# Writing out a six-pass batch loop on all five engines, and moving one normalisation on ScalarE

## The chip, the cores and the metric

The kernel runs on one NeuronCore of a Trainium2 chip. Its five engines run programs of their own and meet only at semaphores: TensorE (PE; its weight loads are listed apart as PEld), VectorE (DVE), ScalarE (ACT), GpSimd (POOL) and SyncE (SP), which issues most of the DMAs. The metric is the device time of one execution in microseconds (us), lower is better. Under 1% either way is no difference that this work calls one.

## The reference

One transformer block over `x` of shape (8, 512, 256): 8 batches of 512 tokens with 256 channels.

```python
h = _layernorm(x) * (1 + ca) + sa                    # ca, sa, ... : per batch, from silu(c) @ wmod
x = x + ga * attn(h)                                 # 16 heads of 16, T5 relative bias, causal softmax
h = _layernorm(x) * (1 + cb) + sb                    # this is h2 below
x = x + gb * moe(h)                                  # 8 experts, top 2, LoRA, silu(h1) * h3
```

## The kernel before, in words

The program has two parts: attention for all eight batches, and then the experts. The change touches the first part alone. Batches are numbered 0 to 7 here.

Each engine has a function `body(kind, b)` that does its share of one batch in `STEPS` = 16 steps, one for each head, and `each_batch` (L152) calls it: once as "first" for batch 0, then in a loop of the hardware (`Fori`) for batches 1 to 6 as "loop", then once as "last" for batch 7, and once as "end", which has only what is left over after batch 7.
One step of head i goes round four engines. PE makes the scores (`scores`, L490) of the next head in the PSUM banks `s_bank`. DVE adds the bias and takes the maximum (`add_bias`, L933), in four pieces of 512, 384, 128 and 256 columns. ACT takes the exponential (`exps`, L655, into `probs`). PE transposes the probabilities of two heads earlier (`transposes`, L511, into `t_bank`), DVE and ACT copy them out (`copy_transposed`, L942 and L664, into `probs_t`), and every fourth head PE multiplies them by the values (`values`, L527, into `y_bank`), which ACT copies to `y_un` (`copy_sums`, L673). In this document a step of a batch runs from the start of DVE's 512-column L933 of its head to that of the next head.

Between these, the other work of a batch is hung on the steps by hand (`AUX_MID`, `AUX_END`): the projections `q`, `k`, `q1`, `k1`, `v0`, `v1` of the batch or of the next one (ACT writes `part_hi`, L632, DVE `part_lo`, L802; SP sends both to memory and brings them back as `q_st` and `k_st`, L318 to L327), and, a batch late, the output projection, the second layer norm and the router of the batch before ("POST"). Batch 0 has no such late work, and batch 7 has no projections for a next batch.

For the second layer norm of the batch before, DVE takes the statistics of `x1` at the end of step 9 (L735, L740), POOL makes `rstd` and `shift` of them (L985 to L1042), and ACT writes `x1 * rstd + shift` to `rows` in four instructions (L706) at `NORM_STEP` = 10. POOL multiplies and adds the modulation (L1045, L1047) and raises `h2_done`, which PE's transposes of h2 (`h2T0`, L456) await in step 13. On ACT the four instructions stand in step 10 between `exps(..., (1,))` and `copy_sums`:

```python
if i == NORM_STEP and kind in ("loop", "last"):
    act.wait_ge(shift_step, 2 * b)
    for tt in range(TT):
        ins = nc.scalar.activation(rows[:, tt, 0:C], x1[:, tt, :], ACT.Identity, ...)
    ins.then_inc(normed[1], 1)
if part and part[2] == len(PV_PARTS) - 1:
    copy_sums(kind, b, i, *part[:2])
```

After a batch, POOL scatters its tokens' rows to the experts' lists in eight indirect DMAs (L1062), and only then turns to the first layer norm of the batch after next (`normalise`, L985 to L996), which PE's `hT0` (L426) awaits in step 5.

Of the kernel before, what the change touches and what calls it, by code (L numbers as in the profile page):

```python
# [31 lines left out]
ACT = mybir.ActivationFunctionType  # L32
# [3 lines left out]
B, T, C = 8, 512, 256  # L36
# [3 lines left out]
TT = T // P  # L40
# [48 lines left out]
NORM_STEP = 10  # L89
# [39 lines left out]
def turn_of(kind, b, name):  # L129

    names = AUX_PRO if kind == "pro" else tasks(kind)
    return start_turn(kind, b) + names.index(name)

def transposed_head(kind, b, i):

    if i >= LAG:
        return None if kind == "end" else (b, i - LAG)
    return None if kind == "first" else (b - 1, H - LAG + i)

def values_part(kind, b, i):

    if i not in PV_AT:
        return None
    back, g, part = PV_AT[i]
    if (back and kind == "first") or (not back and kind == "end"):
        return None
    return b - back, g, part

def each_batch(eng, body):  # L152

    body("first", 0)
    with eng.Fori(1, B - 1) as b:
        body("loop", b)
    body("last", B - 1)
    body("end", B)
# [21 lines left out]
def attention(nc, sem, x, w_attn, b_qk, b_v, w_proj, b_proj, bias_table, onehot, wg, cT, wmod, line_d, qk_d, low_all,  # L180
              low_d, pad_d, rows_d, mod_d, out, k):

    with ExitStack() as ctx:
        def sb(name, shape, dt=F32):
            return ctx.enter_context(nc.sbuf_tensor(name, shape, dt))
# [15 lines left out]
        shift = sb("shift", [P, TT])  # L201
        rstd = [sb(f"rstd{i}", [P, TT]) for i in range(2)]
# [6 lines left out]
        rows = sb("rows", [P, TT, ROW])  # L209
        h2 = rows[:, :, 0:C]  # L210
        x1 = sb("x1", [P, TT, C])
# [67 lines left out]
        stats_done, mv_done, var_done, rstd_done, normed = (  # L279
            [sem(f"{n}{i}") for i in range(2)] for n in ("stats_done", "mv_done", "var_done", "rstd_done", "normed"))  # L280
        shift_step = sem("shift_step")
# [7 lines left out]
        def nth_part(kind, b, name):  # L289

            return 1 if kind == "pro" else 2 * b + (2 if name[1:] else 3)
# [15 lines left out]
        def _(sp):  # L307
# [81 lines left out]
            def body(kind, b):  # L389
# [7 lines left out]
                for i in range(STEPS):  # L397
# [7 lines left out]
                    if i == 9 and kind != "first":  # L405
                        keep_x1(b - 1)

            each_batch(sp, body)
            sp.wait_ge(x1_kept, 16 * (B + 1))

        @block.tensor
        def _(pe):
# [192 lines left out]
                    for name in step_tasks(kind, i, [AUX_END]):  # L605
                        task(kind, b, name)

            each_batch(pe, body)

        @block.scalar  # L610
        def _(act):
            def task(kind, b, name):
                turn = turn_of(kind, b, name)
                bb = 0 if kind == "pro" else b + 1 if name in AHEAD else b - 1 if name in POST else b
                if name == "pos":
                    act.wait_ge(gap_done, bb + 1)
                    nc.scalar.activation(gexp[:], gap[:], ACT.Exp).then_inc(exp_done, 1)
                if name not in ("hT0", "hT1", "q", "q1", "k", "k1", "v0", "v1", "yT0", "yT1", "h2T0", "h2T1"):
                    return
                act.wait_ge(aux_ready, turn + 1)  # L620
                m = 1 if name[1:] == "1" else 0
                if name[:2] == "hT":
                    kc = int(name[-1])
                    act.wait_ge(mod_b_set, bb + 1)
                    nc.scalar.activation(h_t[:, kc, :], aux[:, :], ACT.Identity, bias=mod_b[:, 0, kc:kc + 1],
                                         scale=mod_b[:, 1, kc:kc + 1]).then_inc(aux_free, 1)
                elif name[0] in "qk":
                    i = 0 if name[0] == "q" else 1
                    if kind != "pro":

                        act.wait_ge(stored[i], 32 * (nth_part(kind, b, name) - 1))
                    nc.scalar.activation(part_hi[i][:], aux[:, :], ACT.Identity, bias=k.bqk[:, 2 * i + m:2 * i + m + 1]  # L632
                                         ).then_inc(hi_done, 1)
                elif name[0] == "v":
                    if kind == "first":
                        act.wait_ge(cleared, 4)
                    nc.scalar.copy(v_sb[m][:, :, :, 0:D], aux[:, :].rearrange("p (t h d) -> p t h d", t=TT, d=D)
                                   ).then_inc(aux_free, 1)
                elif name[:2] == "yT":
                    nc.scalar.copy(y_t[:, int(name[-1]), :], aux[:, :]).then_inc(aux_free, 1)  # L640
                elif name[:3] == "h2T":
                    nc.scalar.copy(h2_t[:, int(name[-1]), :], aux[:, :]).then_inc(aux_free, 1)
# [50 lines left out]
            def body(kind, b):  # L693
                for i in range(STEPS):
                    turned, part = transposed_head(kind, b, i), values_part(kind, b, i - 1)
                    if kind != "end":
                        exps(kind, b, i, (0,))
                    if turned:
                        copy_transposed(kind, *turned, 1)
                    if kind != "end":  # L700
                        exps(kind, b, i, (1,))
                    if i == NORM_STEP and kind in ("loop", "last"):

                        act.wait_ge(shift_step, 2 * b)
                        for tt in range(TT):
                            ins = nc.scalar.activation(rows[:, tt, 0:C], x1[:, tt, :], ACT.Identity, bias=shift[:, tt:tt + 1],  # L706
                                                       scale=rstd[1][:, tt:tt + 1])
                        ins.then_inc(normed[1], 1)
                    if part and part[2] == len(PV_PARTS) - 1:
                        copy_sums(kind, b, i, *part[:2])  # L710
                    for name in reads_of(kind, i, 0):
                        task(kind, b, name)
                    for name in reads_of(kind, i, 1):
                        if name in LONG:
                            task(kind, b, name)
                    if turned:
                        copy_transposed(kind, *turned, 2)
                    if kind != "end":
                        exps(kind, b, i, (2,))
                    for name in reads_of(kind, i, 1):  # L720
                        if name not in LONG:
                            task(kind, b, name)

            each_batch(act, body)

        @block.vector
        def _(dve):
# [111 lines left out]
            for tt in range(TT):  # L839
                ins = v.bn_stats(stats0[:, tt, :], xin[:, tt, :])  # L840
            ins.then_inc(x0_step, 1)
            dve.wait_ge(x0_step, 1)
            for tt in range(TT):
                ins = v.bn_aggr(mv0[:, tt, :], stats0[:, tt, :])
# [7 lines left out]
            for tt in range(TT):  # L852
                ins = v.tensor_scalar(xin[:, tt, :], xin[:, tt, :], mv0[:, tt, 0:1], rstd0[:, tt, :], ALU.subtract, ALU.mult)
# [36 lines left out]
            for n in range(2):  # L890
                ins = v.tensor_copy(mod_rows[:, 2 * n:2 * n + 2, :], row_ps[n][0:B, :].rearrange("b (n c) -> b n c", n=2))
# [80 lines left out]
                            modulate(B)  # L972
                            modulate_end(B)

            each_batch(dve, body)

        @block.gpsimd
        def _(pool):
# [116 lines left out]
                else:  # L1095
                    after(kind, b)

            each_batch(pool, body)
def experts(nc, sem, w_all, low_d, b13_all, b2, rows_d, pad_d, out, k):

    with ExitStack() as ctx:
# [460 lines left out]
```

## Time and profile before

| | |
|---|---|
| time, median of 3 runs (us) | 1069.49 (1063.67 to 1073.67) |
| time of the profiled execution (us) | 1069.73 |
| its span, first to last instruction (us) | 1067.4 |
| mean granted clock of TensorE | 0.934 of full speed |
| busy: PE, PEld, DVE, ACT, POOL (share of the span) | 86%, 69%, 63%, 58%, 37% |
| batch 0 begins, batch 1 begins, batch 7 begins (us) | 46.1, 109.8, 576.6 |

The profiled execution took 0.24 us more than the median, and 2.3 us of its time lie outside the span. The last row gives the start of DVE's first L933 of the batch, from the timeline. Attention ends near 700 us, so the six batches of the loop are 44% of the span. Busy shares are means over two parts with different limits and say little here; the timeline and the waits say more.

### The profile page before, as it was taken

Reading aid. Unit: us, or ns where it says so; the run is one execution under the profiler, and the core shown is the slowest. Engines: PE = TensorE matmul, PEld = TensorE weight load, DVE = VectorE, ACT = ScalarE, POOL = GpSimd, SP = SyncE. Lnnn points to the kernel's source line nnn. Section 1 sums busy time; section 2 is a strip of 40 time slices with the busy share of each in tenths; the row PEclk is TensorE's granted clock in tenths of the full one; section 3 lists DMA queues with packets and bytes.
Section 4 is the critical chain, followed back from the end, with each engine's and each line's share of the span. In section 5 each row is a group of like instructions: output and inputs, shape, how many; then the busy total and the mean of one; then the engine's idle time right before and its main releaser. Section 6 shows DMA issues by size and latency. Waiting matters only on the chain. (4 is left out here: it accounts for less than half of the span.)

```text
span 1067.4 us, 22586 instructions
## 1 busy us (share of the span) xinstructions
PE 913.2 (86%) x6666; PEld 733.6 (69%) x6666; DVE 669.2 (63%) x2123; ACT 616.6 (58%) x1413; POOL 395.4 (37%) x402
## 2 busy tenths in 40 slices
PE   6587898898888988988989986318999999999996
PEld 3264576576665656655756754217999999999996
DVE  3686676676766766766867764234566566566553
ACT  2287567667666865865767772014555555555553
POOL 1043301501502421421322023224577666677555
PEclk9899898899999998999999999558999999999999
DMA  7788746746746844845944714178578658676443
GB/s 222 136 184 214 196 99 119 196 97 129 199 105 135 194 102 115 195 105 128 202 113 119 175 55 115 45 210 279 130 187 207 151 149 223 138 179 141 92 86 62
DMA packets 98048, 158.13 MB, mean 148 GB/s; under 512 B 12916, under 2 KB 58741, under 8 KB 97070
## 3 DMA queue, kind: packets, MB, share of 16 engines
q1 hardware_dynamic: 80862, 124.13, 48.4%
q0 software_dynamic: 17104, 33.10, 13.1%
q8 instruction: 28, 0.46, 0.2%
q14 instruction: 54, 0.44, 0.2%
HBM read 104.23 MB, written 65.76 MB: 159 GB/s over the span
## 5 line engine op out<-in xcount | busy, mean ns | idle before, releaser
L655 ACT ACTIVATE probs<-s_bank,neg_max 128x512 f32<-128x512 f32 (+3 forms) x512 | 255.7, 540 | 129.5 <-DVE neg_max L933 127.6
L933 DVE CUSTOM_DVE_ANT_0 s_bank<-s_bank,bias_w 128x512 f32<-128x512 f32 (+3 forms) x512 | 241.0, 512 | 36.5 <-issue 20.1
L511 PE MATMUL t_bank<-ident,probs 128*128 128x128 f32 x1280 | 218.1, 287 | 28.8 <-DVE probs_t L942 24.0
L490 PE MATMUL s_bank<-k_st,q_st 128*128 128x512 f32 (+3 forms) x512 | 177.7, 390 | 23.7 <-DMA k_st<-qk_d 11.8
L511 PEld LDWEIGHTS t_bank<-ident,probs 128*128 128x128 f32 x1280 | 150.7, 147 | 64.6 <-DVE probs_t L942 36.9
L1282 PE MATMUL h_bank<-x_hi,w_hi 128*128 128x256 f32 x560 | 158.8, 284 | 1.5 <-DVE x_lo L1403 1.5
L1282 PE MATMUL h_bank<-x_lo,w_hi 128*128 128x256 f32 x560 | 159.4, 285 | 0.0
L1282 PE MATMUL h_bank<-x_hi,w_lo 128*128 128x256 f32 x560 | 158.8, 284 | 0.0
L664 ACT COPY probs_t<-t_bank 128x512 f32<-128x512 f32 (+1 forms) x256 | 123.8, 484 | 55.6 <-PE t_bank L511 55.4
L490 PEld LDWEIGHTS s_bank<-k_st,q_st 128*128 128x128 f32 x512 | 92.4, 201 | 69.1 <-ACT probs L655 37.1
L1472 POOL DMA_INDIRECT out_x<-y_sb,goal x70 | 110.3, 1576 | 39.5 <-issue 20.9
L527 PE MATMUL y_bank<-probs_t,v_sb 128*32 128x512 f32 (+3 forms) x1024 | 97.3, 479 | 19.3 <-ACT y_un L673 19.3
L1354 ACT ACTIVATE silu<-h_bank,b 128x256 f32<-128x256 f32 x140 | 66.6, 476 | 76.2 <-PE h_bank L1282 74.0
L942 DVE COPY probs_t<-t_bank 128x512 f32<-128x512 f32 x128 | 88.1, 688 | 34.2 <-PE t_bank L511 34.2
L1282 PEld LDWEIGHTS h_bank<-x_hi,w_hi 128*128 128x128 f32 x560 | 106.8, 191 | 1.9 <-issue 1.9
L1282 PEld LDWEIGHTS h_bank<-x_lo,w_hi 128*128 128x128 f32 x560 | 106.2, 190 | 1.3
L1282 PEld LDWEIGHTS h_bank<-x_hi,w_lo 128*128 128x128 f32 x560 | 106.6, 190 | 0.0
L985 POOL TENSOR_SCALAR var<-mv 128x4 f32<-128x4 f32 x15 | 3.5, 235 | 245.1 <-DVE mv L740 245.1
L1344 ACT CAST g_hi<-h_bank 128x256 fp32r<-128x256 f32 x140 | 52.2, 373 | 65.5 <-DVE h_bank L1418 64.4
L1418 DVE SCALAR_TENSOR_TENSOR h_bank<-h_bank,b,silu 128x256 f32<-128x256 f32 x140 | 68.7, 490 | 29.1 <-ACT silu L1354 23.8
L1295 PE MATMUL yb<-w_hi,g_hi 128*128 128x256 f32 x280 | 82.9, 296 | 0.0
L1414 DVE TENSOR_TENSOR g_lo<-h_bank,g_hi 128x256 fp32r<-128x256 f32 x140 | 58.9, 421 | 33.8 <-ACT g_hi L1344 33.8
(186 smaller groups left out, 1633.8 us busy)
## 6 DMA issues: line engine op xcount, KB each, us to landing
q_st<-qk_d SPq DMA_DIRECT2D x128, 128.0 KB, 4.5
k_st<-qk_d SPq DMA_DIRECT2D x128, 128.0 KB, 4.5
rows_d<-pad_d SPq DMA_DIRECT2D x24, 521.0 KB, 6.5
raw<-in_w_all SPq DMA_DIRECT2D x48, 256.0 KB, 3.2
tile_m<-rows_d SPq DMA_DIRECT2D x35, 265.0 KB, 3.4
tile_x<-rows_d SPq DMA_DIRECT2D x36, 256.0 KB, 3.4
qk_d<-part_hi SPq DMA_DIRECT2D x32, 256.0 KB, 4.2
qk_d<-part_lo SPq DMA_DIRECT2D x32, 256.0 KB, 4.5
```

The lines of the kernel that those rows point to most:

```text
L490: mm = pe.matmul(s_bank[n % 4][:, col:col + w], q_st[m][:, hl, j * P:(j + 1) * P], k_st[m][:, hl // 2, 0:w], start=True, stop=True)
L511: mm = pe.transpose(t_bank[n % 2][:, col:col + P], probs[h % 4][:, src:src + P], k.ident[:])
L527: mm = pe.matmul(y_bank[32 * hq:32 * hq + 32, st * P:T], v_sb[m][:, st, h % HH, :], probs_t[:, h % 8, PT_AT[st]:PT_AT[st] + w], start=(st ...
L655: nc.scalar.activation(probs[i % 4][:, P_AT[j]:P_AT[j] + w], s_bank[(3 * i + slot) % 4][:, col:col + w], ACT.Exp, bias=neg_max[:, i % 4, j ...
L664: nc.scalar.copy(probs_t[:, h % 8, at:at + w], t_bank[(3 * h + slot) % 2][:, 0:w]).then_inc(pt_act, 1)
L933: v.tensor_tensor_reduce(s, s, k.bias_w[:, i, T - w:T], -1.0, BIG, ALU.add, ALU.min, neg_max[:, i % 4, j:j + 1]).then_inc(biased, 1)
L942: v.tensor_copy(probs_t[:, h % 8, at:at + w], t_bank[(3 * h + slot) % 2][:, 0:w]).then_inc(pt_dve, 1)
L1282: mm = pe.matmul(h_bank[m][:, which * FT:(which + 1) * FT], w[:, 2 * which + kc, m * P:(m + 1) * P], xs[:, kc, :], start=(q == 0), stop=(q ...
L1295: mm = pe.matmul(yb[u][:, 0:C], gs[:, m, u * P:(u + 1) * P], w[:, 4 + m // 2, (m % 2) * C:(m % 2 + 1) * C], start=(m == 0 and q == 0), sto ...
L1354: nc.scalar.activation(silu[:, m, :], h_bank[m][:, 0:FT], ACT.Silu, bias=b13[:, 0, e, m:m + 1]).then_inc(silu_ready, 1)
L1418: v.scalar_tensor_tensor(out=h_bank[m][:, 0:FT], in0=h_bank[m][:, FT:2 * FT], scalar=b13[:, 1, e, m:m + 1], in1=silu[:, m, :], op0=ALU.add ...
L1472: g.indirect_dma_start(out, bass.IndirectOffsetOnAxis(ap=goal[:, u:u + 1].bitcast(U32), axis=0), y_sb[:, u, :], None, compute_op=ALU.add). ...
```

## The change

`each_batch` becomes `written_out`: on each of the five engines the six loop passes are written one after the other as straight code, with constant counts and addresses. And on ACT the four normalising instructions of L706, with their wait, move from the middle of step 10 to its end, behind `copy_sums`, the task of the step (`k`), the second copy of the transposed probabilities and the last exponential, and so directly ahead of the first exponential of step 11.

```diff
-def each_batch(eng, body):
+def written_out(body):
 
     body("first", 0)
-    with eng.Fori(1, B - 1) as b:
+    for b in range(1, B - 1):
         body("loop", b)
     body("last", B - 1)
     body("end", B)
...
                     if kind != "end":
                         exps(kind, b, i, (1,))
-                    if i == NORM_STEP and kind in ("loop", "last"):
-
-                        act.wait_ge(shift_step, 2 * b)
-                        for tt in range(TT):
-                            ins = nc.scalar.activation(rows[:, tt, 0:C], x1[:, tt, :], ACT.Identity, bias=shift[:, tt:tt + 1],
-                                                       scale=rstd[1][:, tt:tt + 1])
-                        ins.then_inc(normed[1], 1)
                     if part and part[2] == len(PV_PARTS) - 1:
                         copy_sums(kind, b, i, *part[:2])
...
                     for name in reads_of(kind, i, 1):
                         if name not in LONG:
                             task(kind, b, name)
-
-            each_batch(act, body)
+                    if i == NORM_STEP and kind in ("loop", "last"):
+
+                        act.wait_ge(shift_step, 2 * b)
+                        for tt in range(TT):
+                            ins = nc.scalar.activation(rows[:, tt, 0:C], x1[:, tt, :], ACT.Identity, bias=shift[:, tt:tt + 1],
+                                                       scale=rstd[1][:, tt:tt + 1])
+                        ins.then_inc(normed[1], 1)
+
+            written_out(body)
```

The other four engines have the same replacement of `each_batch(engine, body)` by `written_out(body)`.

## Rows read from the trace of the kernel before

**Rows 1.** Waits of the whole span: engine line waited for: us, times, longest us

```profile
DVE s_bank L933 <- issue: 20.1, 5, 4.2
...
PE y_bank L527 <- ACT y_un L673: 19.3, 7, 2.8
...
PE s_bank L490 <- issue: 7.1, 1, 7.1
```

**Rows 2.** Source line L155, the jump: ns min/median/max, first and last start us

```profile
L155 PEldq COMPARE_BRANCH  x6: 76/208/226, 185.8 to 574.7; - x6
...
L155 DVEq COMPARE_BRANCH  x6: 60/68/72, 187.5 to 576.4; - x6
```

**Rows 3.** Timeline of DVE, behind the first jump: start, us, instruction, [idle before]

```profile
191.63 0.70 DVE L933 CUSTOM_DVE_ANT_0 s_bank<-s_bank,bias_w 128x512 f32<-128x512 f32 x1 [4.00 <-issue]
```

**Rows 4.** Windows: step 15 of batches 1, 5, 6; step 1 of batches 2, 3

```profile
core 0: us, PE busy (x) PEld busy (x) DVE busy (x) ACT busy (x) POOL busy (x), PEclk, DMA share, GB/s
183.66:191.63 7.97, 6.12 (x37) 3.67 (x36) 3.79 (x21) 2.73 (x7) 2.60 (x4) 1.00 0.30 99
...
495.56:503.48 7.92, 6.12 (x37) 3.67 (x36) 3.79 (x20) 2.73 (x7) 2.63 (x4) 1.00 0.31 101
572.53:576.63 4.10, 4.08 (x33) 2.98 (x33) 3.79 (x21) 2.73 (x7) 0.01 (x1) 1.00 0.02 4
195.86:201.86 6.00, 5.98 (x35) 4.02 (x28) 3.12 (x12) 3.81 (x8) 2.82 (x3) 0.73 0.89 302
273.91:278.62 4.71, 4.59 (x34) 3.02 (x27) 3.12 (x11) 3.70 (x8) 2.76 (x3) 0.97 0.87 326
```

**Rows 5.** Windows: steps 2 to 9 of batch 1 and of batch 3

```profile
122.23:158.56 36.33, 35.02 (x262) 25.77 (x261) 28.07 (x99) 25.18 (x56) 6.18 (x7) 1.00 0.58 118
278.62:314.93 36.31, 35.00 (x262) 25.80 (x261) 28.06 (x98) 25.17 (x56) 6.31 (x7) 1.00 0.59 123
```

**Rows 6.** Timeline of batch 3: POOL's normalise of x, and PE's hT0

```profile
284.22 4.84 POOL L996 TENSOR_SCALAR xin<-xin,mv,rstd 128x256 f32<-128x256 f32 x4 [0.18 <-POOL rstd L988]
...
293.76 0.65 PE L426 MATMUL aux<-ident,xin 128*128 128x128 f32 x4
```

**Rows 7.** Timeline of steps 10 to 12 of batch 3

```profile
317.78 2.06 ACT L706 ACTIVATE rows<-x,shift,rstd 128x256 f32<-128x256 f32 x4
319.74 0.57 ACT L673 COPY y_un<-y_bank 128x512 f32<-128x512 f32 x1
...
320.36 1.07 PE L527 MATMUL y_bank<-probs_t,v_sb 128*32 128x512 f32 x8 [2.77 <-ACT y_un L673]
...
321.04 0.50 ACT L655 ACTIVATE probs<-s_bank,neg_max 128x256 f32<-128x256 f32 x1
...
322.38 0.69 ACT L655 ACTIVATE probs<-s_bank,neg_max 128x512 f32<-128x512 f32 x1 [0.85 <-DVE neg_max L933]
...
322.97 0.58 ACT L664 COPY probs_t<-t_bank 128x512 f32<-128x512 f32 x1
...
323.60 0.66 PE L511 MATMUL t_bank<-ident,probs 128*128 128x128 f32 x4
...
324.56 0.69 DVE L942 COPY probs_t<-t_bank 128x512 f32<-128x512 f32 x1
```

**Rows 8.** Windows: steps 10 to 13 of batches 3, 5, 6 and 7

```profile
314.93:329.45 14.52, 10.94 (x86) 6.84 (x85) 10.85 (x42) 12.03 (x27) 6.17 (x7) 1.00 0.81 180
...
470.76:487.23 16.47, 13.42 (x86) 8.28 (x85) 11.22 (x42) 12.03 (x27) 6.17 (x7) 0.79 0.84 172
548.99:564.21 15.22, 12.17 (x86) 7.49 (x85) 11.06 (x40) 12.04 (x27) 6.17 (x7) 0.89 0.81 182
617.09:632.48 15.39, 11.40 (x84) 7.39 (x84) 10.43 (x39) 11.36 (x26) 6.17 (x7) 0.89 0.26 72
```

**Rows 9.** Windows: step 14 of batch 3 and of batch 4

```profile
329.45:337.77 8.32, 7.51 (x62) 5.88 (x59) 5.29 (x32) 5.56 (x14) 0.00 (x0) 1.00 0.68 90
...
406.33:417.34 11.01, 10.20 (x61) 7.78 (x59) 5.29 (x32) 5.56 (x14) 0.00 (x0) 0.70 0.47 62
```

More of the change, by code:

```diff
@@ L406, in body @@
                         keep_x1(b - 1)
-            each_batch(sp, body)
+            written_out(body)
             sp.wait_ge(x1_kept, 16 * (B + 1))
@@ L606, in body @@
                         task(kind, b, name)
-            each_batch(pe, body)
+            written_out(body)
         @block.scalar
@@ L722, in body @@
                             task(kind, b, name)
-            each_batch(act, body)
+                    if i == NORM_STEP and kind in ("loop", "last"):
[4 more added lines that the diff above has]
+                        ins.then_inc(normed[1], 1)
+            written_out(body)
         @block.vector
@@ L973, in body @@
                             modulate_end(B)
-            each_batch(dve, body)
+            written_out(body)
         @block.gpsimd
@@ L1096, in body @@
                     after(kind, b)
-            each_batch(pool, body)
+            written_out(body)
 def experts(nc, sem, w_all, low_d, b13_all, b2, rows_d, pad_d, out, k):
```

## The prediction

> **What bounds the kernel now.** Attention goes round PE, DVE and ACT in lock step, so I looked for time in which all three stand still at one place, and for what ends it. I read the waits first. Two entries there are large and repeat once for each batch: DVE idles 20.1 us in five pieces ahead of L933 with "issue" as the cause, which means that nothing the profile knows was awaited; and PE idles 19.3 us in seven pieces of up to 2.8 us until ACT has copied `y_un` [rows 1]. These are the two places that the edits touch. Then the source line of the jump tells where the "issue" pieces lie. DVE jumps back near 187.5 us, and its next instruction starts at 191.63 after 4.00 us of idling [rows 2, 3]. The jumps themselves are short records: 68 ns on DVE, 208 ns on PE. Last, windows cut exactly at step borders turn both into differences between steps with the same work, with TensorE's clock beside each.
>
> **The jump.** Step 15 holds the same instructions in batches 1 to 6 (DVE busy 3.79 us in each), but batches 1 to 5 end with a jump to the loop's start and batch 6 runs on into the code of batch 7. The step takes 7.97 us in batch 1, 7.92 in batch 5 and 4.10 in batch 6 [rows 4]. With the first and last of five for all, the jump costs 5 x (7.945 - 4.10) = 19.2 us, which agrees with the 20.1 us of DVE's waits less what a step without a jump would idle. As straight code all six are like batch 6: 19.2 us.
>
> While DVE stands, PE stands too, and TensorE's granted clock falls. In batch 2 step 1 then takes 6.00 us at a mean granted clock of 0.73 (it lies at 1.2 GHz for a part of the step and at 2.4 for the rest), where batch 3 takes 4.71 at 0.97 [rows 4]. Without the standstill that goes: 1.3 us.
>
> Here a rule is to be weighed. DVE's rows show 4.0 us at the jump, and PE's next to nothing [rows 2, 3]. The Trainium skill ("Runtime: NRT & Kernel Launch", section "Instruction fetch mechanics") says that a taken branch waits for a fetch if its target is outside a window of two pages, and gives most engines room for 512 instructions. DVE has some 205 records in steps 1 to 15 [rows 4, 5, 8, 9]; with as many again for registers and waits, by that figure its body would fit, the jump would be free, and the 19.2 us would belong to something that straight code keeps (a rival below). The row at 4.10 us speaks against that: the same stretch without the jump has no gap.
>
> **Constant counts.** The register instructions that compute the counts go away on every engine. I cost this at nothing: they run in the sequencer ahead of engines that wait for one another. The cover is the slack of the sequencers, and it holds in the rows: step 15 of batch 6 has computed counts and, at a clock of 1.00, PE is busy 4.08 of its 4.10 us. From below, a gain of the 0.02 us that PE idles there, over 96 steps, would be 2 us; from above, nothing speaks for a loss.
>
> **Straight code has to be fetched.** Six copies replace one, so every engine reads new instructions through the whole of attention. The nearest rows are those of batch 1, which is the first pass through the loop's code, and of batch 3, which is a repeat: steps 2 to 9 take 36.33 and 36.31 us [rows 5]. I take nothing; the other end is in the rivals.
>
> **What comes late once the jump is free.** POOL is not held by DVE's jump: it scatters batch 2's rows for a fixed time while the others stand. Without the standstill, step 0 of the next batch comes 3.85 us sooner for everyone but POOL. Its normalise of x ends at 284.22 + 4.84 = 289.06, and PE's hT0 starts at 293.76 [rows 6]: 4.7 us to spare, of which 3.85 go. It still fits, by 0.85 us at worst; if it didn't, each us would cost 5. On SP nothing is moved past anything: its own order stays.
>
> **The moved normalisation.** In batch 3, the only loop batch with the clock at 1.00 throughout, ACT begins L706 at 317.78 and `copy_sums` follows at 319.74, so the block holds ACT for 1.96 us. PE idles 2.77 us for `y_un` and begins `values` at 320.36 [rows 7]. The change lets `copy_sums`, `part_hi` of `k`, the second copy and the last exponential go 1.96 us sooner: the exponential at 319.08 instead of 321.04. The block now stands behind it, from 319.58 to 321.54, and the first exponential of step 11 comes at 321.54 instead of 322.38. ACT had idled 0.85 us there, so of the 1.96 us only 0.85 are earned there. What hangs on it: ACT's copy of `t_bank` 0.59 us later (322.13 instead of 322.97), PE's next transposes 0.63 after that (322.76 to 323.42 instead of 323.60 to 324.26), and DVE's copy of them, at 323.46 instead of 324.56 [rows 7]. So 1.1 us per loop batch reach DVE, which is busy through these steps and sets their pace. The bounds: 0.85 (ACT never catches up) and 1.96 (it all does). In batch 7 there is no `k` behind the block, DVE has run ahead, and I take the whole 1.96. Sum: 6 x 1.1 + 1.96 = 8.6 us; bounds 7.1 and 13.7.
>
> The wait for `shift_step` moves with the block. Behind it on ACT is now the first exponential of step 11, for which DVE, PE and all else wait. But the block ran without a wait at 317.78 and will be called 1.8 us later, so that wait is covered. POOL's L1045 and L1047 start 1.8 us later, and PE's transposes of h2 are three steps off; I cost that at nothing.
>
> **The clock behind the normalisation.** Steps 10 to 13 take 14.52 us at clock 1.00 (batch 3), 16.47 at 0.79 (batch 5) and 15.22 at 0.89 (batch 6); batches 1, 2 and 4 are like batch 6 [rows 8]. So falls of the clock cost 1.95 + 4 x 0.70 = 4.75 us in the loop. They follow PE's 2.77 us of idling, of which the change leaves about 0.8. But batch 3 has the same idling and no fall, so it isn't a sure thing: I take two thirds, 3.2 us, with bounds of 0 and 4.75. Step 14 shows such a fall too (11.01 against 8.32 us, [rows 9]); neither edit removes its cause, and its 2.7 us serve as a bound alone.
>
> **The sum.** 19.2 + 1.3 + 8.6 + 3.2 = 32.3 us. 1069.7 - 32.3 = 1037.4 for an execution like the profiled one, which is 0.24 us above the median: 1037 us.
>
> **Rivals.**
>
> *All of it is earned.* ACT catches up, no clock falls are left, and step 14's goes as well: 19.2 + 1.3 + 13.7 + 4.75 + 2.7 = 41.7, 1028 us. For it: the first exponential's 0.85 us of idling isn't ACT's only one. Against: DVE has little left to run faster.
>
> *The block only changes its victim.* The 1.96 us come back in step 11, as everything waits for that exponential, and the falls of the clock stay: 19.2 + 1.3, 1049 us. For it: ACT is busy 12.03 of 14.52 us in these steps, its densest [rows 8]. Against: the 0.85 us of idling.
>
> *The 4 us are not the jump's.* Something else holds DVE there, which straight code keeps, and with it the fall of the clock: 8.6 + 3.2 = 11.8 us, 1058. For it: PE jumps freely [rows 2]. Against: batch 6. This is what the Trainium skill's figure above ("Runtime: NRT & Kernel Launch", "Instruction fetch mechanics") would make of the change.
>
> *Another wait takes the standstill's place.* PE's single 7.1 us at L490 [rows 1] stand ahead of the first scores of batch 1, where the loop begins; were such a wait behind each jump, the 19.2 us would be lost but for little: 1057. Against: batch 6 again, which runs into batch 7 without one.
>
> *Slower: refilling stalls straight code.* The place is any block of new instructions that isn't there when the engine before it is done, and the price that of DVE's refetch, 4.0 us [rows 3]. The gain is used up at 32.3 / 4.0 = 8 such stalls; with two in each of the six batches, 12 x 4.0 - 32.3 = 16 us are lost: 1085. For it: all five engines fetch at once, beside data. Against: batch 1 in rows 5, and no "issue" wait of DVE but the five.
>
> **How the numbers follow.** Chances: forecast 0.60; all earned 0.12; victim changed 0.14; not the jump 0.05; another wait 0.04; refilling 0.05. The range leaves out the last three (0.14): from 1028, less 3 us for a spread of runs of 1064 to 1074, so 1025, to 1049. Faster by over 1% (under 1058.8 us; 1% is about what a measurement of this kernel can tell from no change) are the first three and half of the next two: 0.91; within 1% 0.04; slower 0.05.
>
> **What would show it.** L155 gone; no "issue" wait of 4 us at DVE's L933; step 15 at 4.1 us in all six; PE's wait for `y_un` under 1 us each; steps 10 to 13 near 13.4 us at clock 1.00; L426 not waiting for POOL. I'd be wrong if "issue" waits turn up inside steps, if ACT's first exponential of step 11 comes as late as before, or if the clock falls elsewhere.

## The result, and the profile after

| | before | after |
|---|---|---|
| time, median of 4 runs each (us) | 1068.74 (1063.67 to 1073.67) | 1042.03 (1035.21 to 1042.44) |
| ratio after / before | | 0.9735 [0.9674, 0.9796] |
| profiled execution, its span (us) | 1069.73, 1067.4 | 1042.0, 1040.3 |
| mean granted clock of TensorE | 0.934 | 0.952 |
| batch 1 begins, batch 7's step 15 begins (us) | 109.81, 640.79 | 109.76, 611.28 |
| from there to the end of the span (us) | 426.6 | 429.0 |

The change made the kernel faster by 26.7 us; 32 were forecast. The spans differ by 27.1 us, and a cut at two borders tells where: from batch 1's first L933 to batch 7's step 15 the time fell from 531.0 to 501.5 us (29.5 us), ahead of that nothing moved, and behind it 2.4 us were lost. The moved block is L720 now; all other line numbers are those of before.

The waits come first here too (engine line waited for: us, times, longest us). Kernel after:

```profile
POOL mod_b L1001 <- DMA rows_d<-rows,slot_b: 27.7, 4, 7.4
...
PE s_bank L490 <- issue: 7.6, 3, 6.9
...
PE y_bank L527 <- ACT y_un L673: 5.5, 7, 0.8
...
PE aux L426 <- POOL xin L996: 4.4, 4, 1.7
```

The five "issue" waits of DVE are gone, and PE's wait for `y_un` has shrunk from 19.3 to 5.5 us, 0.8 at most [rows 1]. The single long "issue" at L490 is where it was. The first and the last line are the news: POOL now waits up to 7.4 us until its scatter has landed (3.8 at most before), and PE waits for POOL's normalised x, which it never did before.

Windows at step borders, as in [rows 4, 5, 8, 9] (window, its length, then busy us of each engine, TensorE's mean clock, share of the DMA engines, GB/s): step 15 of batches 1 and 6; step 1 of batches 2 and 3; steps 2 to 9 of batches 1 and 3; steps 10 to 13 of batches 3 and 7; step 14 of batches 3 and 4; step 6 of batches 3 and 2. Kernel after:

```profile
181.64:185.56 3.92, 3.84 (x30) 2.70 (x30) 3.75 (x21) 2.74 (x7) 0.00 (x0) 1.00 0.14 4
...
543.96:547.88 3.92, 3.83 (x30) 2.70 (x30) 3.75 (x21) 2.74 (x7) 0.00 (x0) 1.00 0.02 4
189.79:194.50 4.71, 3.90 (x23) 2.65 (x21) 3.12 (x11) 3.71 (x8) 3.59 (x4) 1.00 0.81 286
261.19:265.91 4.72, 3.92 (x23) 2.68 (x23) 3.13 (x12) 3.71 (x8) 3.74 (x4) 1.00 0.88 298
122.60:159.71 37.11, 35.04 (x262) 25.80 (x261) 28.02 (x98) 25.33 (x56) 6.33 (x7) 1.00 0.62 120
265.91:303.42 37.51, 35.18 (x262) 25.72 (x261) 28.12 (x99) 25.22 (x56) 8.33 (x10) 1.00 0.56 143
303.42:317.02 13.60, 11.36 (x86) 6.91 (x85) 10.96 (x42) 11.84 (x27) 6.18 (x7) 1.00 0.78 177
...
588.35:601.37 13.02, 10.17 (x84) 6.74 (x84) 10.35 (x39) 11.26 (x26) 6.18 (x7) 1.00 0.30 80
317.02:325.34 8.32, 7.51 (x62) 5.91 (x59) 5.25 (x32) 5.58 (x14) 0.00 (x0) 1.00 0.83 124
389.72:399.63 9.91, 9.09 (x62) 6.61 (x59) 5.35 (x31) 5.58 (x14) 0.00 (x0) 0.83 0.74 108
278.70:285.13 6.43, 5.24 (x43) 4.55 (x42) 3.31 (x12) 4.85 (x11) 3.46 (x3) 1.00 1.08 158
...
207.31:212.47 5.16, 5.05 (x43) 4.54 (x42) 3.20 (x12) 4.84 (x11) 2.09 (x2) 1.00 1.09 145
```

Step 15 is 3.91 or 3.92 us in all six batches, with or without a jump there before. Steps 10 to 13 are 13.60 or 13.61 in every loop batch, at clock 1.00, where they ran from 14.52 to 16.47. Step 6 of batch 3, however, takes 6.43 us where batch 2's takes 5.16. Summed over batches 1 to 7, and with the step lengths of the whole trace:

| steps | before (us) less after | forecast |
|---|---|---|
| 15 | 20.5 | 19.2 |
| 1 | 1.7 | 1.3 |
| 10 to 13 | 12.5 | 8.6 + 3.2 |
| 14 | 1.1 | 0 |
| 2 | 0.2 | 0 |
| 6 | -3.9 | 0 |
| 0, 5, 7, 8, 9 together | -2.7 | 0 |
| sum | 29.5 (by the cut above) | 32.3 |
| behind batch 7's step 15 | -2.4 | 0 |

The timeline of steps 10 to 12 of batch 3 answers [rows 7] (start, us, instruction, idle before). Kernel after:

```profile
306.24 0.59 ACT L673 COPY y_un<-y_bank 128x512 f32<-128x512 f32 x1
...
306.96 1.07 PE L527 MATMUL y_bank<-probs_t,v_sb 128*32 128x512 f32 x8 [0.79 <-ACT y_un L673]
...
307.54 0.52 ACT L655 ACTIVATE probs<-s_bank,neg_max 128x256 f32<-128x256 f32 x1
307.90 2.10 ACT L720 ACTIVATE rows<-x,shift,rstd 128x256 f32<-128x256 f32 x4
...
309.87 0.71 ACT L655 ACTIVATE probs<-s_bank,neg_max 128x512 f32<-128x512 f32 x1
...
311.20 0.63 PE L511 MATMUL t_bank<-ident,probs 128*128 128x128 f32 x4
...
311.93 0.69 DVE L942 COPY probs_t<-t_bank 128x512 f32<-128x512 f32 x1 [0.72 <-PE t_bank L511]
```

The block runs without a wait and straight into step 11's first exponential. Counted from the start of step 10, that exponential comes at 6.45 us (7.45 before) and DVE's copy at 8.51 (9.63 before): the forecast of 1.1 us at DVE was 1.12.

What went wrong is in the timeline of POOL and SP between the scatter of batch 2 and batch 3's `hT0`, to be held against [rows 6]. Kernel after, and below it the same place in the kernel before:

```profile
264.13 3.74 SPq L327 DMA_DIRECT2D q_st<-qk_d  x8
...
267.59 0.96 POOL L1062 DMA_INDIRECT rows_d<-rows,slot_b  x1 [0.30 <-issue]
...
275.53 0.19 POOL L1001 COPY mod_b<-mod_c 128x4 f32<-128x4 f32 x1 [6.98 <-DMA rows_d<-rows,slot_b]
...
277.31 4.85 POOL L996 TENSOR_SCALAR xin<-xin,mv,rstd 128x256 f32<-128x256 f32 x4 [0.18 <-POOL rstd L988]
...
282.31 0.63 PE L426 MATMUL aux<-ident,xin 128*128 128x128 f32 x4 [1.08 <-POOL xin L996]
```

```profile
276.32 0.96 POOL L1062 DMA_INDIRECT rows_d<-rows,slot_b  x1 [0.30 <-issue]
...
277.68 3.78 SPq L327 DMA_DIRECT2D q_st<-qk_d  x8
...
280.75 0.19 POOL L1001 COPY mod_b<-mod_c 128x4 f32 x1 [3.47 <-DMA rows_d<-rows,slot_b]
282.61 0.23 POOL L985 TENSOR_SCALAR var<-mv 128x4 f32<-128x4 f32 x1 [1.67 <-DVE mv L740]
```

Before, POOL began its eight indirect DMAs in the standstill, and the last went out 1.36 us ahead of SP's eight reads of `q_st`. After, those reads begin 3.46 us ahead of the last one, and POOL then waits 6.98 us for the landing instead of 3.47. Before, it also waited 1.67 us for DVE's statistics (`mv`) once the rows had landed; after, they are there by then. POOL's normalise ends at 282.16, and PE has waited 1.08 us for it.

### The profile page after: what moved, and what is told of

The parts are those of the page before. It is cut to its first block and busy times, and to the rows that moved or that the text cites. A ratio compares the mean times of both kernels' runs of the same rounds, so it can differ in the third digit from the quotient of the medians.

```text
span 1040.3 us, 20859 instructions
## 1 busy us (share of the span) xinstructions
PE 897.7 (86%) x6666; PEld 721.7 (69%) x6666; DVE 667.8 (64%) x2123; ACT 615.8 (59%) x1413; POOL 396.1 (38%) x402
## 3 DMA queue, kind: packets, MB, share of 16 engines
q0 software_dynamic: 17104, 33.10, 13.8%
## 5 line engine op out<-in xcount | busy, mean ns | idle before, releaser
L933 DVE CUSTOM_DVE_ANT_0 s_bank<-s_bank,bias_w 128x512 f32<-128x512 f32 (+3 forms) x512 | 240.2, 510 | 13.9 <-PE s_bank L490 13.9
L511 PE MATMUL t_bank<-ident,probs 128*128 128x128 f32 x1280 | 209.2, 278 | 19.6 <-DVE probs_t L942 9.8
L490 PE MATMUL s_bank<-k_st,q_st 128*128 128x512 f32 (+3 forms) x512 | 173.3, 381 | 27.4 <-DMA k_st<-qk_d 10.7
L511 PEld LDWEIGHTS t_bank<-ident,probs 128*128 128x128 f32 x1280 | 145.3, 142 | 55.2 <-issue 24.9
L490 PEld LDWEIGHTS s_bank<-k_st,q_st 128*128 128x128 f32 x512 | 88.8, 194 | 71.1 <-ACT probs L655 35.6
L942 DVE COPY probs_t<-t_bank 128x512 f32<-128x512 f32 x128 | 88.0, 688 | 39.2 <-PE t_bank L511 39.2
L527 PE MATMUL y_bank<-probs_t,v_sb 128*32 128x512 f32 (+3 forms) x1024 | 90.5, 450 | 5.5 <-ACT y_un L673 5.5
```

Source lines behind the costliest of these rows:

```text
L490: mm = pe.matmul(s_bank[n % 4][:, col:col + w], q_st[m][:, hl, j * P:(j + 1) * P], k_st[m][:, hl // 2, 0:w], start=True, stop=True)
L511: mm = pe.transpose(t_bank[n % 2][:, col:col + P], probs[h % 4][:, src:src + P], k.ident[:])
L527: mm = pe.matmul(y_bank[32 * hq:32 * hq + 32, st * P:T], v_sb[m][:, st, h % HH, :], probs_t[:, h % 8, PT_AT[st]:PT_AT[st] + w], start=(st ...
L933: v.tensor_tensor_reduce(s, s, k.bias_w[:, i, T - w:T], -1.0, BIG, ALU.add, ALU.min, neg_max[:, i % 4, j:j + 1]).then_inc(biased, 1)
L942: v.tensor_copy(probs_t[:, h % 8, at:at + w], t_bank[(3 * h + slot) % 2][:, 0:w]).then_inc(pt_dve, 1)
```

## The experiments

Kernels of one group ran on one chip beside the kernel before. "Attention" is the cut from batch 1's start to batch 7's step 15: 531.0 us before, 501.5 after. First group; the kernel before has a median of 1070.42 us there (13 runs).

**u_all: the straight code alone.** All five engines written out, the block of L706 left in the middle of step 10.

```diff
-    with eng.Fori(1, B - 1) as b:
+    for b in range(1, B - 1):
         body("loop", b)
```

> Straight code on all five engines, L706 at its old place in the middle of step 10. Theory (the jump of VectorE is the one cost of the loop): step 15 of batches 1 to 5 falls from 7.9 to about 4.0 us, step 1 is 4.71 us throughout, steps 10 to 13 stay at 14.5 to 15.3 us, and hT0 waits 1 to 2 us for GpSimd in some batches; span about 1049 us, some 18 under the kernel before. Rival (the computed counts cost time too): the steps without a jump also get shorter, by more than 0.1 us each, and the span is under 1043.

Measured: 1057.02 us, ratio 0.9854 [0.9791, 0.9917]; attention 511.8. Attention fell by 19.2 us, where 18 were expected of the span; the traced span is 1057.8 and not 1049, as the part behind attention took 434.4 us in this execution (426.6 before). Step 15 is 3.92 at most, steps 10 to 13 keep 14.6 to 16.2 us, and PE waits 4.5 us in five pieces for POOL's x. So the wait for POOL comes with the straight code and has nothing to do with the moved block.

**u_dve: straight code on DVE alone**, the other four engines in the loop.

```diff
-            each_batch(dve, body)
+            written_out(body)
```

> Straight code on VectorE alone; the other four keep the loop and its computed counts; L706 at its old place. Theory: the same as straight code on all five within 2 us, about 1049 us of span. Rival (each engine's jump, or its computed counts, costs a share): no more than a half of the gain, 1058 or above.

Measured: 1056.58 us, ratio 0.9867 [0.9810, 0.9924]; attention 509.6. Windows of step 15 of batch 1, step 1 of batch 2 and steps 10 to 13 of batch 3, and the wait that the block causes, in u_dve:

```profile
182.73:186.65 3.92, 3.90 (x32) 2.80 (x32) 3.75 (x21) 2.74 (x7) 0.00 (x0) 1.00 0.01 3
190.88:195.59 4.71, 3.76 (x21) 2.52 (x20) 3.12 (x11) 3.71 (x8) 3.60 (x4) 1.00 0.86 305
305.30:321.35 16.05, 13.03 (x86) 8.23 (x85) 11.09 (x40) 12.06 (x27) 6.17 (x7) 0.79 0.85 176
```

```profile
PE y_bank L536 <- ACT y_un L682: 19.3, 7, 2.8
```

One engine's jump is the whole effect: step 15 and step 1 are as in the kernel after, and steps 10 to 13, with the clock's falls, are untouched. Attention fell by 21.4 us, where jump and step 1 were put at 20.5; the traced span fell by 15.8, since the part behind attention took 432.0 us in this execution. The medians of the group differ by 13.8.

**u_not_dve: straight code on the other four**, DVE in the loop (the edit is against u_all).

```diff
-            written_out(body)
+            each_batch(dve, body)
```

> Straight code on the four engines other than VectorE; L706 at its old place. Theory: the five waits of 4.0 us ahead of L933 stay, and the time is that of the kernel before within 3 us (1064 to 1070 of span). Rival (shares for each engine): 1057 or below.

Measured: 1072.12 us, ratio 1.0009 [0.9975, 1.0044]; attention 534.6. DVE stands five times as before (L942 is add_bias here):

```profile
DVE s_bank L942 <- issue: 20.2, 5, 4.2
```

Without the jump and the computed counts, and with six copies to fetch, the other four engines gain and lose nothing that can be measured.

**n_only: the moved block alone**, the loop kept on all five engines (the edit is against the kernel after).

```diff
-    for b in range(1, B - 1):
+    with eng.Fori(1, B - 1) as b:
         body("loop", b)
```

> The loop as before on all engines; L706 at the end of step 10. Theory: steps 10 to 13 take 13.6 us at full clock in the loop, 10 to 12 us less in all with the falls of the clock that go; the 4 us at each jump stay, and with them hT0 never waits for GpSimd; span about 1056 us. Rival (the gain of the move depends on the straight code, as TensorE's clock still falls behind each jump): 1062 or above.

Measured: 1056.27 us, ratio 0.9862 [0.9802, 0.9922]; attention 515.8. Steps 10 to 13 of batch 3, and the waits, in n_only:

```profile
309.66:323.23 13.57, 11.20 (x86) 6.86 (x85) 11.00 (x40) 11.82 (x27) 6.17 (x7) 1.00 0.83 171
```

```profile
DVE s_bank L933 <- issue: 19.6, 5, 4.1
...
PE y_bank L527 <- ACT y_un L673: 5.7, 7, 0.8
```

The block alone takes steps 10 to 13 to 13.6 us and ends the clock's falls there, while the jump's standstill stays. The two parts come near to adding up: 0.9867 x 0.9862 = 0.9731, and the whole change has 0.9735, though each of these ratios is known to about 0.006 only. In attention the parts gain 21.4 and 15.2 us, 36.6 together; the whole change gained 29.5 us in the execution above and 35.8 in the next run, both with a wait for POOL. So the gain comes from these two places, DVE's jump and the block's place on ACT. Open were the jump's mechanism and the wait for POOL. Second group; the kernel before has 1066.38 us there (11 runs).

**after_again: the kernel after, once more**, without an edit, as the base for the next ones.

> The changed kernel as it is, timed beside the next ones: about 1042 us, 26 to 28 under the kernel before; hT0 waits 1 to 2 us for GpSimd in two to four batches.

Measured: 1037.24 us (6 runs), ratio 0.9722 [0.9690, 0.9754]; attention 495.2. PE waits for POOL 2.5 us in three pieces; step 6 is 7.23 in batch 5 and 5.17 to 5.82 elsewhere. So the wait's size varies between executions of the same kernel.

**late_wait: POOL doesn't await the scatter ahead of its normalise of x.** The wait for the landing, and the release of the buffer that hangs on it, move behind it.

```diff
-                pool.wait_ge(scattered, 16 * 2 * TT * (p + 1))
-                pool.sem_inc(rows_free, 1)
...
+            def scatter_landed(p):
+                pool.wait_ge(scattered, 16 * 2 * TT * (p + 1))
+                pool.sem_inc(rows_free, 1)
...
+                if b > 1:
+                    scatter_landed(b - 2)
...
+            scatter_landed(B - 1)
```

> The changed kernel, but GpSimd waits for the landing of a batch's scatter only behind the next batch's normalise of x. Theory (the scatter's landing, slowed by SyncE's own transfers, makes normalise late and hT0 with it): hT0 never waits for GpSimd, step 6 takes 5.2 to 5.4 us in all batches, some 4 us less than the changed kernel, about 1038 us. Rival (step 6 is long for another reason, such as the transfers alone): step 6 keeps 5.5 to 7.1 us in batches 3 to 6 and the time stays at 1042.

Measured: 1033.57 us (5 runs), ratio 0.9691 [0.9656, 0.9725]. Batch 3's normalise and `hT0`, then windows of steps 2 to 9 and of step 6 of batch 4, in late_wait:

```profile
268.80 4.84 POOL L996 TENSOR_SCALAR xin<-xin,mv,rstd 128x256 f32<-128x256 f32 x4 [0.18 <-POOL rstd L988]
...
278.38 0.60 PE L426 MATMUL aux<-ident,xin 128*128 128x128 f32 x4
```

```profile
335.84:372.10 36.26, 35.03 (x262) 25.73 (x261) 28.04 (x98) 25.22 (x56) 8.34 (x10) 1.00 0.59 148
348.64:353.81 5.17, 5.06 (x43) 4.55 (x42) 3.21 (x13) 4.85 (x11) 0.00 (x0) 1.00 1.09 142
```

POOL is done 4.74 us ahead of PE again, the spare time of the kernel before [rows 6]; step 6 is 5.17 us in five of the six loop batches (5.35 in the other), and the median is 3.7 us under that of the kernel after on the same chip. Step 6 shows the wait as the place of the loss. The time shows it less surely: attention took 495.7 us in the traced execution and 495.2 in after_again's, because two falls of the clock (step 12 of batch 3, step 14 of batch 6) cost 1.6 us each here and none fell there. The last fence also speaks against refilling: without the late x, steps 2 to 9 of batches 3 to 6 take 36.26 or 36.27 us, against 36.31 in the loop [rows 5]. One small exception repeats: step 9 of batch 2 takes 0.35 us longer than batch 3's in all eight kernels with DVE written out, and in none of the four with DVE in a loop. Its cause is open.

**pool_norm: late_wait, and the normalisation of h2 done by GpSimd.** POOL does the four instructions in ACT's place, and doesn't need its own two for `shift` any more.

```diff
...
-                    g.tensor_tensor(shift[:], mv[1][:, :, 0], rstd[1][:], ALU.mult).then_inc(shift_step, 1)
-                    pool.wait_ge(shift_step, 2 * p + 1)
-                    g.tensor_tensor(shift[:], k.zeros[:], shift[:], ALU.subtract).then_inc(shift_step, 1)
+                    for tt in range(TT):
+                        ins = g.tensor_scalar(rows[:, tt, 0:C], x1[:, tt, :], mv[1][:, tt, 0:1], rstd[1][:, tt:tt + 1],
+                                              ALU.subtract, ALU.mult)
+                    ins.then_inc(normed[1], 1)
...
```

> As late_wait, and the normalisation of h2 is done by GpSimd in four instructions in place of ScalarE's four and the two that made shift. Theory (what the moved block still costs is ScalarE's 1.96 us ahead of step 11's first exponential): steps 10 to 13 fall from 13.6 to 12.6 us in the loop, 6 to 8 us less in all, about 1031 us. Rival (GpSimd's 4.9 us make h2 late): h2T0 waits in step 13 by 1 us or more in each batch and the time is that of late_wait or worse.

Measured: 1032.85 us (6 runs), ratio 0.9676 [0.9643, 0.9709]; attention 490.0. Steps 10 to 13 of batch 3 in pool_norm:

```profile
297.77:310.44 12.67, 11.12 (x86) 6.91 (x85) 10.82 (x40) 10.10 (x23) 10.61 (x9) 1.00 0.89 186
```

The last 0.9 us that the block cost a loop batch are gone (12.67 against 13.60), and PE's transposes of h2 don't wait. The medians of pool_norm and late_wait lie within each other's intervals all the same: step 14 took 9.9 us instead of 8.3 in three batches of this execution, and the part behind attention 433.1 us. So what the change of engine is worth shows in these steps and not in the time. Against the kernel after on the same chip the two medians are 3.7 and 4.4 us lower, though the intervals of the ratios just overlap (0.9690 to 0.9754 there); against the kernel before both are faster by over 3%.

**dve_pair: the kernel after, with DVE in a loop of three passes, two batches in each.** Its two jumps back stand ahead of batches 3 and 5.

```diff
+def two_a_pass(eng, body):
...
+    with eng.Fori(1, B - 1, 2) as b:
+        body("loop", b)
+        body("loop", b + 1)
...
-            written_out(body)
+            two_a_pass(dve, body)
```

> The changed kernel, but VectorE has a loop again, with two batches in its body: three passes, two jumps back. Theory (a price for each jump): two waits of about 4 us ahead of L933, behind batches 2 and 4, and none elsewhere; span 7 to 8 us above the changed kernel's. Rival (a price for looped code or computed counts): shorter waits in all batches, or a gain lost in proportion to the batches in the loop (20 us).

Measured: 1040.89 us, one run; attention 505.1. The run is 3.7 us above after_again's median, and attention 9.9 us above its, where 7 to 8 were expected of the span. Its waits, and the end of the scatter in batch 2 (no jump ahead of it) and in batch 3 (behind a jump):

```profile
DVE s_bank L943 <- issue: 7.8, 2, 4.0
```

```profile
190.23 3.73 SPq L337 DMA_DIRECT2D q_st<-qk_d  x8
...
193.53 0.96 POOL L1072 DMA_INDIRECT rows_d<-rows,slot_b  x1 [0.30 <-issue]
...
201.85 0.19 POOL L1011 COPY mod_b<-mod_c 128x4 f32<-128x4 f32 x1 [7.36 <-DMA rows_d<-rows,slot_b]
...
266.22 0.96 POOL L1072 DMA_INDIRECT rows_d<-rows,slot_b  x1 [0.30 <-issue]
...
267.50 3.87 SPq L337 DMA_DIRECT2D q_st<-qk_d  x8
...
270.19 0.19 POOL L1011 COPY mod_b<-mod_c 128x4 f32<-128x4 f32 x1 [3.01 <-DMA rows_d<-rows,slot_b]
```

Two jumps, two waits of 3.9 us on average; the wait goes with the jump and not with a batch. And one kernel shows both fates of the scatter: behind a jump it lands in 3.0 us (batches 3 and 5), without one in 6.3 to 7.4 (batches 2, 4 and 6), and step 6 is 5.16 and 5.17 us there and 5.62 to 6.80 here. In all five, the quick scatters have their last DMA issued ahead of the `q_st` reads, and the slow ones have not.

Third group, one run each; the kernel before has 1074.21 us there.

**pe_pair: the same loop of pairs on PE alone.**

```diff
-            written_out(body)
+            two_a_pass(pe, body)
```

> The changed kernel, but TensorE has a loop again, with two batches in its body (some 2200 records a pass, where the kernel before had 1110 and jumped without a wait). Theory (a jump is free as long as the body it goes back to is still loaded): at two batches the body is no longer there, and TensorE waits 2 to 5 us behind batches 2 and 4, in step 15 or step 0, so the span is 4 to 10 us above the changed kernel's. Rival (TensorE's jumps are free whatever the body, as only VectorE's sequencer is slow to jump): step 15 stays at 3.9 to 4.1 us everywhere.

Measured: 1042.96 us; attention 501.6. The jump's line on PE (ns min/median/max, first and last start), and step 0 of batches 3 and 2, in pe_pair:

```profile
L164 PEldq COMPARE_BRANCH  x3: 83/3884/3938, 255.9 to 546.9; - x3
```

```profile
257.84:264.17 6.33, 4.25 (x38) 2.80 (x34) 3.24 (x11) 3.34 (x7) 4.37 (x6) 1.00 0.54 198
186.15:190.39 4.24, 4.24 (x38) 2.78 (x34) 3.13 (x12) 3.22 (x7) 2.68 (x4) 1.00 0.50 177
```

With one batch in the body (486 multiplications, as many weight loads, 138 register and wait records: 1110) PE's jump took 76 to 226 ns [rows 2]; with two, both jumps back take 3.9 us and only the exit is short. Step 0 behind the jump is 2.1 us longer in batch 3, so some of PE's wait lies beside other work, and 3.4 us longer in batch 5, where the mean clock is 0.78. Around the exit, where the branch is short, step 15 of batch 6 and step 0 of batch 7 take 5.63 and 6.54 us, at clocks of 0.69 and 0.75; why the clock fell there is open.

What the wait is shows in the packets that bring code, which the trace lists in queues of their own (queue, packets, MB, share of the DMA engines). The kernel before from 190 to 575 us, and below it pe_pair from 190 to 540:

```profile
q14 instruction: 24, 0.20, 0.2%
```

```profile
q8 instruction: 25, 0.41, 0.5%
q14 instruction: 20, 0.16, 0.2%
```

In the kernel before, q8 brings nothing in batches 2 to 5, and it brings packets there only in kernels in which PE's code is written out or doubled, so it serves PE. q14 brings 5 packets of 8 KB in each of these batches, though the code they repeat stays the same; in u_dve, where only DVE has left the loop, it brings 2 or 3. So PE, ACT, POOL and SP kept their loops' code, and DVE fetched its body anew in every pass. At all 17 jumps behind which DVE waited (before, u_not_dve, n_only, dve_pair), one packet of q14 starts 1.8 to 2.3 us behind the jump, and DVE goes on 1.5 to 1.8 us after its end. Behind PE's two jumps here one of q8 starts after 1.0 and 1.5 us.

**act_pair: the same on ACT alone.**

```diff
-            written_out(body)
+            two_a_pass(act, body)
```

> The changed kernel, but ScalarE has a loop again, with two batches in its body (some 480 records a pass; the kernel before had 242 and jumped without a wait, VectorE had 345 and waited 4.0 us). Theory: the body is larger than VectorE's was, so ScalarE waits about 4 us behind batches 2 and 4, and step 15 or step 0 there is 2 to 4 us longer. Rival (only VectorE's sequencer is slow to jump): no such wait, span as the changed kernel's within 3 us.

Measured: 1047.12 us; its batch 0 ran long (batch 1 begins at 114.7), and attention took 501.2. ACT's first exponential behind the jump at 260.05, in act_pair:

```profile
262.69 0.69 ACT L665 ACTIVATE probs<-s_bank,neg_max 128x512 f32<-128x512 f32 x1 [1.52 <-DVE neg_max L943]
```

ACT's queue does nothing for 2.4 us behind this jump and 2.6 behind the other, with a packet of q14 in each gap, where it went on after 0.2 us in the kernel before; only 1.52 us of the first show as idling, put down to DVE. Step 0 takes 4.47 and 4.66 us in batches 3 and 5, behind a jump, where 4.23 is the rule. So ACT's larger body waits too, but for less than the 4 us expected, and the two jumps cost next to nothing. Around the exit steps 15 and 0 are longer here too, 4.96 and 5.80 us, at clocks of 0.93 and 0.77.

## Why the prediction was right, and which step failed

**The jump: right.** 19.2 us forecast, 20.5 in step 15. Before, the five jumps are 39.9 us of step 15 less 5 x 4.10 = 19.4; the rest is 6 x 0.19, since the step without a jump takes 3.92 and not 4.10. u_dve shows the whole of it with DVE alone. The rule that stood against it has one part borne out and one not. The Trainium skill ("Runtime: NRT & Kernel Launch", section "Instruction fetch mechanics") has a taken branch wait for a fetch if its target is outside a window of two pages: the packets of q14 in DVE's 17 waits, and of q8 in PE's two, agree. By the Trainium skill's room for 512 instructions, as I applied it, DVE's body, 345 records for a batch in the trace (204 on the engine, 141 on its queue), would have stayed and jumped freely; it was fetched anew and waited 4.0 us, and there the measurement decides. The 2048 instructions that the same section of the Trainium skill gives PE do fit: 1110 records jumped freely and twice as many did not. "PE jumps freely" was no evidence for another cause: PE's jump waits as well, once its body is doubled.

**Constant counts: small, and inside the bounds.** The 0.19 us of step 15 appear in u_dve and the kernel after, and not in u_not_dve and n_only, whose batch 6 has 4.09 and 4.10. So they belong to DVE's own loop code (141 queue records a batch before, 73 after), some 1.1 us in all against the bound of 2. In dve_pair the step takes 4.01 us where computed counts are all that is left of the loop, and 4.10 at the loop's exit, so about a half is the counts and the rest the loop's end. My argument, that PE was busy nearly all of that step, did not see it: PE's busy time shrank along with the step, from 4.08 to 3.84 us. That the sum stayed inside the bound was luck: 0.02 us a step had been allowed.

**The clock in step 1: right**, 1.7 for 1.3.

**The moved normalisation and the clock behind it: right in place, a little short in size.** Batch 3 earned 0.92 us for the 1.1 forecast and batch 7 2.37 for 1.96, so 6 x 0.92 + 2.37 = 7.9 for 8.6. In batch 7 the clock rose from 0.89 to 1.00 as well [rows 8], which the forecast had left out, so the block's own share there is smaller by an unknown part. The rest of the 12.5, 4.6 us, is the clock of the loop: I had taken two thirds of 4.75 and nearly all of it came, so this was 1.4 us too careful. In the four traced kernels with PE's idling at 2.7 to 2.8 us the clock fell in steps 10 to 13 of 21 of the 24 loop batches, in the eight with 0.76 to 0.85 us in 1 of 48 (late_wait, step 12 of batch 3, 5.86 for 4.28 us).

**What failed: POOL's lateness.** The step "It still fits, by 0.85 us at worst". Two terms of it were off. The scatter's "fixed time" holds for its issuing (10.0 us before and after), but POOL's wait for its landing became 3.5 us longer in batch 3 (6.98 for 3.47). And of the 4.7 us to spare not all of the 3.85 had to go: POOL had waited 1.67 us for `mv` before, and `mv` comes sooner with the rest of the batch. 4.7 - 3.85 + 1.67 - 3.51 is -1.0 us, and PE waited 1.08; without the longer landing some 2.5 us would have been left. In batches 4 and 5 it waited 1.47 and 1.70 us, and step 6 lost 3.9 us in all. The forecast named the victim of a miss ("if it didn't, each us would cost 5"), but it shifted only the end of POOL's work in time, and not what the eight DMAs meet in the queues. SP's order "stays" on SP; against POOL it moved. late_wait gives step 6 back, dve_pair turns its loss on and off with the jump.

That the reads of `q_st` are what the scatter waits behind is argued from the order; no kernel ran without these reads. The order fits in every case there is: of the 50 scatters of batches 1 to 5 in the ten traced kernels where POOL awaits the landing ahead of its normalise of x, 18 had the last DMA issued ahead of the reads and kept POOL waiting 2.7 to 4.8 us, and 32 had not and kept it waiting 5.3 to 8.0. (Where POOL is in the loop, 0.70 to 0.76 us of the wait lie behind the last landing, as straight code 0.23; this doesn't mix the two groups.) It fits better than the jump does: in pe_pair both batches 3 and 5 begin behind a jump, and POOL waits 6.40 us in batch 3, where the last DMA went out 0.9 us behind the first read, and 4.36 in batch 5, where all went out ahead. u_dve, with the order of the kernel after, lost less at PE (0.2 us) than u_all (4.5), POOL's waits being 5.6 to 6.1 us against 6.1 to 7.4. Whether straight code on the other engines adds to the landing is open.

**What I left out.** Steps 0, 5, 7, 8 and 9 lost 2.7 us, over a half of it in batch 1 (step 8, 7.21 for 6.31; step 0, 8.13 for 7.71); after_again's batch 1 has 6.17 in step 8, so a part is the execution's own; another 0.35 us is the pause in step 9 of batch 2. The part behind attention took 2.4 us more. It took from 424.9 (u_not_dve) to 434.4 us (u_all) over all the kernels, none of which changes its code; the spread is larger than the loss, and its cause stays open. Step 14 still has falls of the clock, now in batches 4 and 7 (9.91 us, at 0.83), where batches 1 and 4 had them before; that it came out 1.1 us shorter is luck. So is a part of the small miss in all: steps 15, 1, 2, 10 to 13 and 14 gave 3.8 us more than forecast, and hid that much of the 9.0 us lost elsewhere.

**The rivals.** "All of it is earned" is not what happened: the block earned 0.92 us a loop batch and not 1.96, step 14's falls stayed, and the POOL wait came on top; "the block only changes its victim" falls with n_only, "not the jump's" with u_dve, "refilling stalls straight code" with late_wait's 36.26 us, but for the one pause of 0.35 us, and "another wait" is true of a place that it didn't name: 4.4 us at L426, not 7 at each L490.

## What to carry to other kernels

In this kernel a hardware loop's jump was free or cost 2.4 to 4 us, depending on the engine and on the length of its body, so look at the wait of each engine behind its jump and at the packets of the instruction queues, and write out only the engine that waits: here DVE alone gave all that five gave. When a standstill goes, don't just slide the work that ran through it: list the transfers that it was ahead of and is now behind, and don't count on a landing time that was measured in the old order (3.5 us here became 7). A block of one engine's work belongs behind whatever another engine waits for at that point, and if an engine with time to spare can do it, on that one (0.9 us a batch in these steps).

## What the runs showed of the hardware

- The wait behind a jump is about the same on two engines, 3.9 to 4.0 us on DVE on average (one batch or two in the body) and 3.9 on PE (two), and shorter on ACT, 2.4 and 2.6. A packet of code comes in during each of these waits. A body of 242 records jumped freely on ACT and one of twice that waited; 345 waited on DVE; 1110 jumped freely on PE and twice that waited. The bodies that jumped freely fetched nothing in the passes behind the first. Sizes between were not run. On PE the branch's own record is long (3.9 us), on DVE and ACT it stays at 40 to 72 ns and the wait shows only in what follows.
- The same eight indirect DMAs kept POOL waiting for their landing 2.7 to 4.8 us where all were issued ahead of SP's eight reads of `q_st`, and 5.3 to 8.0 where the reads began first (18 and 32 scatters).
- TensorE's clock fell in steps 10 to 13 behind 2.7 to 2.8 us of idling at L527 in 21 of 24 loop batches, and behind 0.76 to 0.85 us in 1 of 48.
